# Softmax quotient by logarithm, exponential and one Newton step instead of VectorE's reciprocal

**Profile.** One profiled execution on the slowest core, in us unless ns is written; L12 is line 12 of the kernel. 1 busy time (PEld: TensorE's weight loads), 2 busy tenths in 40 slices (PEclk: granted clock), 3 DMA queues, 4 the chain that ended last, 5 costly groups with the idle time before them and its releaser, 6 DMA issues.

```text
span 742.0 us, 8971 instructions
## 1 busy us (share of the span) xinstructions
PE 539.5 (73%) x3165; PEld 398.9 (54%) x3165; DVE 350.5 (47%) x1102; ACT 236.0 (32%) x444; POOL 270.4 (36%) x396
## 2 busy tenths in 40 slices
PE   1787893429297867597999501999707977999997
PEld 1543482419245543443458401999704436699997
DVE  3859538711556542159326601333147686233334
ACT  1651532104153531051413000633105415344442
POOL 3860848472322301055203576155638115000000
PEclk9988696558789898788755555999956986899999
DMA  9996400010520002960000112221161000000002
GB/s 285 297 143 184 153 1 0 21 37 14 176 109 1 0 1 96 230 185 1 0 1 0 33 53 60 58 71 52 32 180 55 1 0 1 0 1 1 1 1 57
DMA packets 62190, 48.10 MB, mean 65 GB/s; under 512 B 6283, under 2 KB 53415, under 8 KB 62018
## 3 DMA queue, kind: packets, MB, share of 16 engines
q1 hardware_dynamic: 59074, 42.47, 21.8%
q0 software_dynamic: 3072, 5.06, 2.1%
HBM read 35.10 MB, written 13.68 MB: 66 GB/s over the span
## 4 chain that ended last, share of the span: by engine, by line
PE 60%; DVE 16%; POOL 10%; issue 6%; DMA 4%; ACT 2%; SPq 1%; POOLq 0%; DVEq 0%
PE ps L955 8%; PE ps L917 6%; POOL tok L1728 5%; PE ps L603 4%; PE ps L707 4%; PE ps L591 4%; PE ps L856 3%; PE ps L857 3%; PE ps L858 3%; DVE st L1221 3%; DVE rz L1309 3%; PE ps L636 2%; PE ps L646 2%; PE ps L762 2%; PE ps L713 2%
## 5 line engine op out<-in xcount | busy, mean ns | idle before, releaser
L591 PE MATMUL ps<-con,xn 128*128 128x128 f32 (+1 forms) x160 | 37.4, 378 | 67.2 <-ACT xn L1117 35.1
L1647 POOL TENSOR_SCALAR negmean<-mv 128x4 f32<-128x4 f32 x44 | 11.0, 251 | 163.8 <-DVE mv L1224 162.8
L591 PEld LDWEIGHTS ps<-con,xn 128*128 128x128 f32 (+1 forms) x160 | 24.7, 187 | 84.5 <-DVE xn L1237 72.6
L1804 POOL DMA_INDIRECT res<-qT,dest x48 | 47.4, 988 | 60.4 <-DVE qT L1473 50.1
L1499 DVE SCALAR_TENSOR_TENSOR x<-ps,gate,x 128x128 f32<-128x128 f32 x128 | 36.0, 344 | 63.1 <-PE ps L955 63.1
L955 PEld LDWEIGHTS ps<-moe_w,big 128*128 128x128 f32 x512 | 63.1, 196 | 4.1 <-issue 1.6
L955 PE MATMUL ps<-moe_w,big 128*128 128x128 f32 x512 | 63.6, 279 | 0.0
L1159 ACT ACTIVATE big<-ps,col 128x512 f32<-128x512 f32 x64 | 44.0, 688 | 59.4 <-PE ps L858 58.9
L1728 POOL DMA_INDIRECT tok<-r,to_slot x48 | 47.3, 986 | 31.5 <-DVE to_slot L1383 17.8
L1144 ACT ACTIVATE big<-ps 128x320 f32<-128x320 f32 x64 | 27.2, 440 | 77.3 <-PE ps L858 77.1
L1117 ACT ACTIVATE xn<-x,negmean,rstd 128x128 f32<-128x128 f32 x48 | 21.0, 485 | 89.9 <-POOL negmean L1650 89.8
(11 more groups left out here) (274 smaller groups left out, 1214.7 us busy)
## 6 DMA issues: line engine op xcount, KB each, us to landing
ring<-in_ew SPq DMA_DIRECT2D x21, 256.0 KB, 4.9
moe_w<-in_m0w SPq DMA_DIRECT2D x16, 256.0 KB, 6.4
moe_w<-in_m2w SPq DMA_DIRECT2D x16, 256.0 KB, 5.6
big<-res SPq DMA_DIRECT2D x12, 256.0 KB, 4.6
moe_w<-in_ew SPq DMA_DIRECT2D x11, 256.0 KB, 5.8
tok<-zero SPq DMA_DIRECT2D x1, 2580.0 KB, 30.2
big<-tok SPq DMA_DIRECT2D x8, 322.5 KB, 3.2
ring<-in_ewg SPq DMA_DIRECT2D x9, 256.0 KB, 5.0
```

What stands on the lines that cost most here:

```text
L591: last = nc.tensor.transpose(ps[2 * t][0:width, cols(c)], source[src][:, C * t + c, 0:width], ident)
L1804: g_.indirect_dma_start(out=res_d[name], out_offset=bass.IndirectOffsetOnAxis(ap=dest[:, at:at + 1], axis=0), in_=ysb[:, e % 2, cols(b)], ...
```

**Timings so far.**

| | before |
|---|---|
| median of 3 runs | 738.34 us (736.36 to 740.83) |
| the profiled execution | 743.86 us, span 742.0 us |
| TensorE matmul busy | 539.5 us (73%) |
| VectorE busy | 350.5 us (47%) |
| ScalarE busy | 236.0 us (32%) |
| GpSimd busy | 270.4 us (36%) |
| chain that ended last | PE 60%, DVE 16%, POOL 10%, issue 6%, DMA 4%, ACT 2% |
| L1309 reciprocal, 128 x 512 | 12 times, 40.1 us, mean 3346 ns |

**Computes.**

```python
def _mha(q, k, v, Wq, bq, Wk, bk, Wv, bv, Wo, bo):
    ...
    scores = jnp.einsum('bqhd,bkhd->bhqk', qh, kh) / jnp.asarray(np.sqrt(dh), q.dtype)
    attn = jax.nn.softmax(scores, axis=-1)
    out = jnp.einsum('bhqk,bkhd->bqhd', attn, vh).reshape(Bq, Lq, Dm)
    return out @ Wo + bo
```

**Modification.** The 1/z of each tile is made in four steps: ScalarE writes ln z to qT (the projected queries of the tile, no longer read at that stage), then exp(-ln z) over it; VectorE computes z*y, then (z*y - 2)*y, which is minus the Newton-refined reciprocal, and multiplies it by the weighted values. The sign is taken back in the selector by which the values are spread over heads. The buffer rz and the wait on the quotient of the tile ahead go away.

```diff
+        if n in BY_DIM:
+
+            sel = -sel
...
-        rz = sb("rz", [P, S])
...
+            def mix(name):
+                k = n["mix"]
+                n["mix"] += 1
+
+                def stage(t):
+                    act.wait_ge(z_mm, 4 * k + t + 1)
+                    A(qT[:, t, :], ps[2 * t + 1][:, :], ACT.Ln).then_inc(z_log, 1)
+                    act.wait_ge(z_log, 4 * k + t + 1)
+                    A(qT[:, t, :], qT[:, t, :], ACT.Exp, scale=-1.0).then_inc(z_inv, 1)
+                return stage
...
                 def stage(t):
-                    dve.wait_ge(z_mm, 4 * k + t + 1)
-                    if 4 * k + t:
-                        dve.wait_ge(mixed, 4 * k + t)
-                    link(v.reciprocal(rz[:, :], ps[2 * t + 1][:, :]))
+                    dve.wait_ge(z_inv, 4 * k + t + 1)
+
+                    link(v.tensor_tensor(xT[:, t, :], ps[2 * t + 1][:, :], qT[:, t, :], ALU.mult))
+                    link(v.scalar_tensor_tensor(out=xT[:, t, :], in0=xT[:, t, :], scalar=2.0, in1=qT[:, t, :],
+                                                op0=ALU.subtract, op1=ALU.mult))
                     dve.wait_ge(av_mm, 4 * att + t + 1)
-                    v.tensor_tensor(xT[:, t, :], ps[2 * t][:, :], rz[:, :], ALU.mult).then_inc(mixed, 1)
+                    v.tensor_tensor(xT[:, t, :], ps[2 * t][:, :], xT[:, t, :], ALU.mult).then_inc(mixed, 1)
```

More of the change, by code:

```diff
@@ L403, in build @@
         av_mm = sem("av_mm")
-        z_mm, mixed = sem("z_mm"), sem("mixed")
+        z_mm, z_log, z_inv, mixed = sem("z_mm"), sem("z_log"), sem("z_inv"), sem("mixed")
         h_mm, h_act, y_mm, y_used = sem("h_mm"), sem("h_act"), sem("y_mm"), sem("y_used")
@@ L1031, in _ @@
             A = nc.scalar.activation
-            n = dict(turn=0, proj=0, blk=0, h=0, moe=0, norm=0, scale=0)
+            n = dict(turn=0, proj=0, blk=0, h=0, moe=0, norm=0, scale=0, mix=0)
             def turn(src, width, affine, fold):
@@ L1119, in scale @@
                 return stage
-            make = dict(stats=stats, scale=scale, turn=turn, project=project, prob=prob, up=up, dscore=dscore, dturn=dturn)
+            make = dict(stats=stats, scale=scale, turn=turn, project=project, prob=prob, up=up, dscore=dscore, dturn=dturn, mix=mix)
             def round_keys(name):
```

**Estimate beforehand.** It took TensorE to bound each attention's first half, then VectorE from tile 2's sums on; 5.8 us at tile 3 and 1.2 at tile 2 make 7, so 738.3 - 7 is 731 us, 8 in 10 between 726 and 740.

**Outcome.** The kernel now needs 0.59% more time.

| | before | changed |
|---|---|---|
| median of 20 runs | 738.81 us (735.99 to 744.22) | 742.40 us (739.66 to 750.55) |
| ratio changed to before | | 1.0059, 95% interval 1.0031 to 1.0087 |
| profiled execution, span | 743.86 us, 742.0 us | 743.01 us, 741.2 us |
| VectorE busy | 350.5 us | 328.5 us |
| ScalarE busy | 236.0 us | 280.9 us |

The kernel became slower by 0.6%, 4.4 us by the ratio, though VectorE has 22 us less to do.

A forecast was written before the change was run, and what follows sets the result against it.

The forecast's parts named there:

- logarithm and exponential need no table load of their own: ScalarE's part of each quotient: one table set was taken to have both functions, so the 7 us held no load.
- the way to the other side: Two table loads of 1.28 us per tile: tile 2's quotient 5.5 us, TensorE's queue held, kernel near 746 us; slower 0.16.
- Tile 3, two cheap VectorE operations for a reciprocal: In each attention, two operations of at most 0.69 us replace 3.3 us: 1.9 us saved, three times, 5.8 us.
- Tile 2, 3.0 us in place of 3.4: In each attention, the whole new sequence is exposed, about 3.0 instead of 3.37 us: 0.4 us, three times, 1.2 us.
- Tiles 0 and 1 beside the path: In each attention's first half TensorE is the limit, so the quotients of these tiles give nothing.
- TensorE keeping its clock through the shorter wait: TensorE waits less for the last tile and may keep its clock, which could add a microsecond or two.

**Why the prediction was wrong.**

The prediction was 731 us, range 726 to 740, with 0.70 for faster; the kernel takes 742.4 us, 0.6% more than before.

**The step that failed: that logarithm and exponential need no table load of their own.** The sum of 7 us had no load in it; loads stood only in the way to the other side, at 0.16. The changed kernel has 24 of them, one of 1283 ns in front of each logarithm and each exponential of a quotient. They are the main cause of the outcome: with one table set that holds both functions loaded ahead, and not a word else altered, the kernel took 733.5 us against 737.9 before (ratio 0.9935, 0.9901 to 0.9970), and the three attention stretches (each from its first transpose of maxima to the next transpose of tokens) took 85.7 us together, where the changed kernel took 98.1 and 96.7 in two profiles and the kernel before 92.9 and 92.8. So with the loads away 4.8 us of the forecast 7 are gained. From the changed kernel to that one the time fell by about 9 us by the ratios, and the stretches by 11.0 to 12.4, so what the loads did inside the attentions is enough for the whole of it.

The prediction leaned on the Trainium skill, "ScalarE: Activation LUTs", section "Table sets: the hidden batching unit", which names a set with exp and ln and counts one load for a logarithm followed by an exponential. The set exists, as the kernel that loads it ahead shows with 6 loads in all; in the changed kernel the automatic placement didn't use it and put a load in front of every change of function. The Trainium skill, "ScalarE activation tables: per-element evaluation and per-set limits", section "Table sets in the compiler and the runtime", says that loads are placed per block by the greedy longest run of one set. The trace of the changed kernel doesn't agree, with 24 loads in runs that one set can serve, and the measurement decides.

**Tile 3, two cheap VectorE operations for a reciprocal, 1.9 us saved three times: right.** In the changed kernel they begin at 69.74 us and the last product at 71.16, 1.4 us, where the reciprocal took 3.3. With logarithm and exponential at tile 3 alone, loads kept, the kernel took 733.1 us against 737.9 (ratio 0.9928, 0.9901 to 0.9955), and the stretches shrank by 6.3 us, with 5.8 forecast. There the loads and both activations end 0.4 us before VectorE is free.

**Tile 2, 3.0 us in place of 3.4: wrong in the kernel as built, right without the loads.** From the end of its sums to its last product it took 5.2 us in the first attention, near the 5.5 of the prediction's way to the other side, and 3.5 before; without the loads it took 2.8 us. TensorE waited 2.0 us for its xT, where it had waited 0.4.

**Tiles 0 and 1 beside the path: wrong once loads are there.** In the first attention TensorE waited 1.0 us for tile 0's xT and in the third 1.4 us for tile 1's (and 2.0 for tile 2's, 0.4 before), since its order puts the output projection of a tile ahead of scores and sums of later tiles: in the first attention tile 0's ahead of tile 3's scores. In the second it waited 2.0 us for tile 0, about 1 us of it because a Newton step took 1.68 us there in place of the 0.69 of the prediction's sum. Without the loads they are beside the path again. ScalarE's queue has a part in it: two loads, a logarithm and an exponential are 3.8 us, and its gap between two tiles was 2.3 to 3.6 us before, so the next tile's own exponentials start late too, and with them the logarithm behind them. In the third attention, where the exponentials of a tile come in two groups, the first scores of tile 3 in the changed kernel (589.98 us, 0.73 us) were done at 590.7, and their exponentials began at 592.02; before, the same scores ran at 591.34 and their exponentials began at 591.93. Timeline of the changed kernel:

```profile
589.98 0.73 PE L715 MATMUL ps<-bigR,neg 128*128 128x512 f32 x2
...
591.70 0.73 PE L715 MATMUL ps<-bigR,neg 128*128 128x512 f32 x2
...
592.02 2.41 ACT L1076 ACTIVATE big<-ps,m3c 128x512 f32<-128x512 f32 x4
```

The four exponentials (two of tile 3, two of tile 2), 1.26 us each pair and apart before, now run in one piece behind the loads. TensorE didn't wait for them; but tile 1's sums were done at 593.4, and the load ahead of its logarithm began only at 594.45, when ScalarE was through. With the loads in the queue but no quotient behind them, the stretches stayed at 92.7 and 92.4 us: it takes a quotient that waits to turn the loads into lost time there. (The times of that kernel, 743.1 us, were nonetheless 0.6% over before; its traces place that outside the attentions, and the reason is open.)

**The way to the other side: right in kind, too dear in size.** It gave 746 us, and the loss was 4.4 us by the ratio. Tile 3 kept its gain of 1.9 us per attention under the loads, which that price doesn't name; that this is the whole difference isn't shown.

**TensorE keeping its clock through the shorter wait, a microsecond or two: not seen.** The output projection of tile 3 took 2.08 us behind a wait of 2.78 us in all three attentions, as it had behind one of 4.72, where most others took 1.16; the mean granted clock was 0.804 over the profile, 0.802 before.

**What to carry to other kernels.**

Before moving work to ScalarE, count the changes of function in its own order and check in the profile how many table loads appear: that one set holds both functions doesn't mean that it is the one loaded. Ask of each load what waits behind it: the same 2.6 us lengthened the attention at the tile whose result was awaited and not at a tile with slack. That is no promise for the whole kernel: with 24 loads that nothing waited for, it took 743.1 us against 737.9, for a reason that is open. When an engine's busy time falls (VectorE by 22 us) and the kernel slows down, follow one tile from its input to the instruction that waits for it, through every engine.

**What the runs showed of the hardware.**

A table load starts before the sums that its activation waits for: in the kernel with logarithm and exponential at tile 3 alone the load ran at 61.45 us and the logarithm only at 64.54. That can hide the first load of a pair. The second one stood between the logarithm and its exponential all 12 times in the changed kernel.

The Newton step, which has both inputs in SBUF, took 0.69 us as a rule. In the second attention, while GpSimd was working on weights in SBUF, it took 1.68 and 1.12 us at tiles 0 and 1 of the changed kernel, 1.56 and 1.01 in its second profile, and 1.60 once in the kernel with one table set; the products with an input in PSUM stayed at 0.69 us throughout (691 to 693 ns for the last product). At tile 3 alone, with GpSimd done with the weights, it was 0.69 all three times. That GpSimd is the cause is the likely reading; no run took its work away. Timeline of the changed kernel:

```profile
332.42 1.27 POOL L1726 TENSOR_TENSOR moe_r<-moe_w,ring_r 128x512 fp32r<-128x512 f32 x1
332.56 1.68 DVE L1322 SCALAR_TENSOR_TENSOR xT<-xT,qT 128x512 f32<-128x512 f32 x1
```

Two executions of one kernel (the one with the loads alone) differed by 9.6 us in span with attention stretches equal to 0.3 us. A comparison of two profiles by their spans would have called the changed kernel faster by 0.8 us, when 20 runs of each put it 0.6% behind.
